# Order of the mask and product matmuls in the shifted scores of a vision transformer block

### Which function is being tuned?

```python
h = concat(cls_tok, patches(x) @ W_tok.T + b + positions)       # 64 x 37 x 256
z = layernorm(h)
q, k, v = (z @ W.T / 16 for W in (W_query, W_key, W_value))     # 16 heads of 16
s = where(causal, q @ k.T * 16 ** -0.5, -inf)
h = h + (softmax(s) @ v) @ W_proj.T / 16
y, ys = quant_fp8(layernorm(h)); w, ws = quant_fp8(W_ffn)
out = h + bfloat16((y @ w.T) * (ys * ws) + ffn_bias)
```

### Which lines change?

`shifted_scores` first issues the sixteen mask and maximum matmuls of both tiles, and then the twelve products of tile 0 and the twelve of tile 1. The instructions, their operands and the semaphores are the same; `shifted_done` still counts up after the last product of each tile.

```diff
                         pe.matmul(scores[b][:, s // 4, (s % 4) * ROWS:(s % 4 + 1) * ROWS],
                                   aux_keys_wide[:, at:at + WIDE], aux_bf[:, :],
                                   start=(s % 4 == 0), stop=False, skip_group_check=True)
+                for b in range(2):
                     for half in range(HALVES):
                         for k, (ks, qs) in enumerate(products):
                             for j in range(2):
```

### Where does the old version spend its time?

The page is one execution under the profiler, slowest core; times in us unless marked ns, Lnnn a source line. Parts: engine busy times, 40 slices in busy tenths (PEclk is TensorE's granted clock), DMA queues, the critical chain, the costliest instruction groups (busy, mean ns, idle before and its releaser), DMA issues.

```text
span 342.0 us, 8260 instructions
## 1 busy us (share of the span) xinstructions
PE 302.9 (89%) x3120; PEld 241.8 (71%) x3120; DVE 266.1 (78%) x626; ACT 163.8 (48%) x276; POOL 220.6 (64%) x278
## 2 busy tenths in 40 slices
PE   7779996999999999999999999999999999625552
PEld 4657785988888788789789788887887876313331
DVE  3547499678798698697896887986986966689995
ACT  5327653346554653762664565546526633034420
POOL 8262858577777757957957877777477466225561
PEclk9989999699999999999999999999999999955555
DMA  7611110110110110110110101100000000001114
GB/s 250 206 51 39 43 40 4 40 41 2 43 42 0 42 43 2 41 42 3 43 42 0 49 34 42 40 2 3 3 3 0 2 2 3 0 0 51 55 53 126
DMA packets 7888, 13.05 MB, mean 38 GB/s; under 512 B 1309, under 2 KB 4138, under 8 KB 7850
## 3 DMA queue, kind: packets, MB, share of 16 engines
q1 hardware_dynamic: 7850, 12.53, 12.6%
HBM read 10.10 MB, written 2.42 MB: 37 GB/s over the span
## 4 chain that ended last, share of the span: by engine, by line
PE 70%; DVE 7%; POOL 7%; issue 7%; ACT 3%; DMA 2%; SPq 2%; POOLq 0%; DVEq 0%; ACTq 0%
PE bank L354 12%; PE scores L461 9%; PE bank L396 8%; PE bank L385 6%; PE scores L491 6%; PE scores L454 5%; PE bank L504 5%; PE bank L424 5%; PE bank L475 4%; PE scores L496 4%; POOL y_fp L859 4%; DMA x_sb<-x_groups 2%; PE bank L333 1%; PE bank L432 1%; POOL h L865 1%
## 5 line engine op out<-in xcount | busy, mean ns | idle before, releaser
L821 POOL TENSOR_TENSOR probs_low<-probs,probs_high 111x888 f16<-111x888 f32 (+1 forms) x44 | 80.2, 1842 | 2.7 <-ACT probs_high L672 2.7
L806 POOL TENSOR_TENSOR q_low<-q_full,q_high 128x444 fp32r<-128x444 f32 x22 | 26.3, 1199 | 29.5 <-DVE q_high L937 29.5
L950 DVE TENSOR_REDUCE row_max<-scores 111x8 f32<-111x888 f32 (+1 forms) x44 | 45.0, 1044 | 0.1
L782 POOL TENSOR_TENSOR var_eps<-mean_var,eps_col 111x1 f32<-111x1 f32 (+1 forms) x44 | 9.3, 212 | 52.4 <-DVE mean_var L918 27.2
L672 ACT ACTIVATE probs<-scores 111x888 f32<-111x888 f32 (+1 forms) x44 | 39.6, 900 | 3.0 <-PE scores L461 3.0
L672 ACT ACTIVATE probs_high<-scores 111x888 f16<-111x888 f32 (+1 forms) x44 | 39.8, 904 | 0.0
L354 PE MATMUL bank<-w_tok_high,x_high 128*111 128x256 f32 (+1 forms) x126 | 37.9, 301 | 1.4 <-DVE tok L908 1.3
L799 POOL TENSOR_TENSOR x_low<-x_sb,x_high 128x666 fp32r<-128x666 f32 (+1 forms) x22 | 35.1, 1597 | 2.0 <-ACT x_high L615 1.9
L354 PE MATMUL bank<-w_tok_low,x_high 128*111 128x256 f32 (+1 forms) x126 | 36.2, 287 | 0.0
L354 PE MATMUL bank<-w_tok_high,x_low 128*111 128x256 f32 (+1 forms) x126 | 36.1, 286 | 0.0
L504 PE MATMUL bank<-warm 128*111 128x444 bf16 x118 | 28.2, 378 | 1.3 <-POOL warm L759 1.3
(11 more groups left out here) (143 smaller groups left out, 867.0 us busy)
## 6 DMA issues: line engine op xcount, KB each, us to landing
x_sb<-x_groups SPq DMA_DIRECT2D x22, 333.0 KB, 2.9
out<-h SPq DMA_DIRECT2D x10, 192.0 KB
w_tok_sb<-w_tok SPq DMA_DIRECT2D x2, 384.0 KB, 4.3
out<-h SPq DMA_DIRECT2D x10, 30.0 KB
w_q_sb<-w_q SPq DMA_DIRECT2D x1, 256.0 KB, 4.5
w_k_sb<-w_k SPq DMA_DIRECT2D x1, 256.0 KB, 8.0
w_v_sb<-w_v SPq DMA_DIRECT2D x1, 256.0 KB, 8.2
w_ffn_sb<-w_ffn SPq DMA_DIRECT2D x1, 256.0 KB, 7.2
```

The lines of the kernel that those rows point to most:

```text
L821: pool.tensor_tensor(slots_of(probs_low, b, n), probs[0:n, part, 0:n], slots_of(probs_high, b, n), ALU.subtract).then_inc(probs_low_ready, 1)
L950: dve.tensor_reduce(row_max[0:n, b * 8:(b + 1) * 8].rearrange("p (j s) -> p j s", j=2), scores[b][0:n, :, 0:4 * ROWS].rearrange("p j (s t) ...
```

### How fast was the old version?

| | |
|---|---|
| median of three runs | 342.41 us (342.03 to 342.65) |
| profiled execution: its own time / span | 343.8 us / 342.0 us |
| mean granted TensorE clock | 0.925 of full speed |
| PE (matmul) busy | 302.9 us, 89% of the span |
| VectorE (DVE) busy | 266.1 us, 78% |
| GpSimd (POOL) busy | 220.6 us, 64% |
| ScalarE (ACT) busy | 163.8 us, 48% |
| chain that ended last | PE 70%, DVE 7%, POOL 7%, issue 7%, ACT 3% |

### What happened to the run time?

The kernel now needs 0.54% more time.

The changed kernel took 345.12 us (median of 20 runs, 342.55 to 347.71), the kernel before 343.00 us beside it (20 runs, 341.85 to 344.49). The ratio is 1.0054, with a 95% interval of 1.0035 to 1.0073: slower by about 1.9 us. The single times are spread twice as widely as before; 11 of 20 lie above 345 us, and none did before.

The account below looks back on a forecast made before the run. PE, almost without a gap in the attention phase, would save 0.18 us a group but wait for late exponentials: +0.15 us per odd group, about 0 per even one, 11 pairs, 342.4 + 1.6 = 344.0 us, range 340.0 to 346.0 us.

Parts of the forecast that it names:

- Step 1: PE, shifted scores: one switch of each kind between mask and product form goes, 0.18 us a group, 4.0 us over 22.
- Step 2: Odd group: exponentials slip 0.36 to 0.43 us against 0.28 us slack, so PE restarts later; +0.15 us.
- Step 3: Even group: before its transposes an earlier PE waits for the next normalisation; gains at most 0.06 us, counted as about 0.
- Step 4: Sum over the attention phase: 11 pairs of groups, no recovery inside a pair, give +1.6 us.
- The other side: Exponentials slip less than their slack, or other engines move forward with PE: 338.4 us; faster by over 0.2%, chance 0.27.

### Why the forecast of a small loss held, and why its sum did not

**The outcome.** The change made the kernel slower, 345.12 against 343.00 us, ratio 1.0054 (1.0035 to 1.0073). The forecast was 344.0 from 342.4 us, a loss of 1.6 us; the measured one is about 1.9 us. Direction and size agree, but the terms behind them do not.

**The main cause.** In the new order PE finishes the shifted scores of a group in 2.00 instead of 2.61 us, and nothing else gets faster: two groups take 23.97 us, before and after, since PE's next work waits for VectorE and ScalarE. The saved time becomes idle time, 1.0 us in 24, and now and then PE is granted a lower clock: 1.2 instead of 2.4 GHz for 3.4 us, at a cost of 1.1 to 1.6 us each time in five profiles. With three matmuls on zeros in the place of the saved time, order and late exponentials unchanged, the kernel took 342.70 us beside 342.71 us, ratio 0.9989 (0.9970 to 1.0007), and its times ran from 341.80 to 343.94 us where those of the change ran from 342.55 to 347.71 us. These are two series; in the one with the filled kernel, the kernels with the new order in a part of the groups and nothing filled took 346.05 and 344.05 us.

The clocks of the single executions say the same. In the series of the filled kernel their mean granted clock was 0.927 with the gaps filled, 0.925 for the kernel before, 0.921 with the new order in the last four groups, 0.919 with the old order and a third of the products left out, and 0.916 with the new order in all but the last four groups. Of the 20 executions of the changed kernel (mean 0.919), the six with a clock of 0.912 or 0.913 took 345.15 to 347.71 us, and the eight with 0.922 or more took 342.55 to 345.21 us. It is a rough measure, as it also counts phases in which PE has little to do.

Chance has a part in it: two profiles of the changed kernel have nearly the same idle time at the same place of the drain, the last 37 to 39 us of the attention phase (1.29 and 1.35 us busy of 2 us), and only one shows the fall to 1.2 GHz there, which made the drain 38.89 instead of 37.57 us. The Trainium skill, TensorE: Matmul & The Clock Gate, Part 1, says that the throttled state is the default and that activity releases it, and, of a kernel's start, that the number of slow matmuls differs between runs of one kernel. The traces agree with the first in that the kernels with more idle time have the lower mean clock, 0.916 to 0.921 against 0.925; two profiles alike up to the fall bear out the second in the drain.

**Step 1, what PE saves: mis-sized.** The forecast counted two switches between forms of matmul, 0.18 us a group; it was 0.61 us (2.61 - 2.00). It missed that the products of the two tiles use different 32-row groups of PE. With the mask matmuls no longer between them, products of tile 1 start while those of tile 0 still run: the first stood at 171.15 us in one group, 0.31 us after the first of tile 0. The Trainium skill, TensorEngine Tiling (Array Packing), Key Properties, says that tiles of the array load weights and multiply in parallel; the trace shows it for these 32 x 222 products.

**Step 2, an odd group loses 0.15 us: wrong.** The exponentials did slip, but by 0.26 us, less than the forecast 0.36 to 0.43 us, and the slack was 0.28 us. The mask matmuls in front took 0.89 us instead of 0.50 us, so scores were late by 0.39 us, and 0.13 us of it was absorbed, it seems by ScalarE, which before was still busy with a copy (0.36 us from 149.40 us on) when the scores were ready at 149.47 us. PE's plain scores of tile 1 start to within 0.01 us at the same point of the cycle, since the late exponentials still ended 0.05 us before PE needed them.

**Step 3, an even group gains nothing: right, but for another wait.** The transposes of the layer norms stand where they stood, to 0.01 us. The forecast let PE wait there for the second normalisation on ScalarE. PE now waits earlier, for 0.6 us: the plain scores of tile 0 need the exponentials of that tile, which stand behind the first normalisation, as the forecast had it, and start when they did.

**Step 4, 11 pairs times 0.15 us: wrong in place.** The steady part loses nothing. The delay of the exponentials is paid once, in the drain, where no other work hides it: 0.4 us (37.57 and 37.59 us in two profiles in which the clock falls only at the very end of the drain, where PE is nearly without work; 37.18 us before). This is the mechanism of the forecast, at a quarter of its price.

**What the forecast left out.** It had no term for the granted clock. The remaining 1.5 us of the 1.9 us are put down to falls of the clock, about one more per execution; that number is an estimate, for a profile shows one execution. The mean clocks agree with it: 0.919 for the change and 0.925 for the kernel before (in another series) make 55.6 and 51.2 us at the lower level, a difference of 4.4 us, or 1.3 falls of 3.4 us. Shown are the price of a fall, that falls occur in the drain and in the steady part of the kernels with an idler PE (a pair of 25.41 instead of 23.97 us), and that the kernel with the idle time filled shows no loss. With the new order in all but the last four groups, where the drain was 37.18 us as before, the ratio was still 1.0059 (1.0025 to 1.0093); with it in the last four alone it was 1.0041 (1.0012 to 1.0069).

**The other side.** The forecast priced full use of the saving at 338.4 us. It didn't come, because PE's work and the round through the other engines happened to take nearly the same time: with PE busy 1.0 us less in 24, a pair of groups still takes 23.97 us. In the steady part before, the chain of waits went along PE nearly everywhere, and that said only that PE had hardly any idle time, not that it alone set the pace.

**What stays open.** A second series of the same changed kernel gave 343.35 beside 343.19 us, ratio 1.0020 (0.9990 to 1.0050), so by itself it doesn't show a loss. With the gaps filled in groups 1 to 17 only, the kernel took 344.43 us in that series, ratio 1.0030 (1.0004 to 1.0057), at a mean clock of 0.924 against 0.922 for the kernel before: here the mean clock does not explain the time. How often the clock falls seems to differ between series. And the kernel of before with a third of the products left out, idle for 0.8 of 24 us against 0.2 before and 1.2 after, was not slower (0.9994, 0.9966 to 1.0023), though its mean clock was as low as that of the change, 0.919. Its drain was 0.64 us shorter in the profile; that this and the missing work elsewhere made up for the clock is argued and not shown.

### What carries over to other kernels?

When an engine shows as fully busy, look at how late its inputs come before pricing a saving on it: here `attn_low`, the exponentials and the layer norms came 0.06 to 0.28 us before PE used them, and a faster PE only waited. On TensorE the wait is not free, for the granted clock may fall after it; compare the spread of many executions and the clock in the windows, and try the change with the saved time filled by idle matmuls before judging it. A delay of a producer that is hidden in the steady part can still be paid in the drain, here with 0.4 us.

### What did the runs show of the hardware?

Products on different 32-row groups of PE overlap across the end of one tile's series: 24 products and the way to the next projection took 1.11 us together instead of two times 0.8 us. Of four profiles of kernels in which PE has gaps of 0.2 to 0.6 us in the steady part, two show a fall of the granted clock there; of the four without such gaps, none does. A fall to 1.2 GHz for 3.4 us cost 1.44 us in a steady pair in two different kernels, and 1.32 us in the drain.
